# A convolution and LoRA feed-forward kernel: first taps loaded in two pieces, one weight remainder moved from VectorE to GpSimd, and the order of table steps, splits and last products changed

### What does this kernel compute?

```python
kernel = 2.0 * einsum('hn,hnl->hl', Cs, exp(dtA[:, :, None] * arange(L))).real
y = irfft(rfft(u_m, 2 * L) * rfft(kernel, 2 * L))[..., :L] + u_m * D[:, None]
y = y * mask[:, None, :]                       # here u = x: 128 x 32 x 512
z = einsum('bth,erh->bter', y, A[active])
alpha = softmax(log(prior + EPS) + y @ W_router.T + router_b)
out = x + y @ W_base.T + b_base + einsum('bteo,bte->bto', (z @ B) * SCALING, alpha)
```

### What does the change do?

- The load of head 0's taps becomes two: columns 0-127, then 128-511. ScalarE rounds the first block as soon as it is there. TensorE runs one warm-up product less ahead of the first convolution (`WARM_UP` 1 for 2), and one (`FILL`) behind the three products of the first block.
- `w_lo` of block 3 is made by GpSimd, no longer by VectorE; GpSimd's last powers of the decays of heads 8-15 (4, 8, 16) come behind `t_lo` of head 1.
- VectorE makes the fine turns and offset of heads 8-15 ahead of `t_lo` of head 0, `t_lo` of head 1 ahead of the mask of head 0, the fine whole part behind that mask, and the fine rest behind `c_lo` of head 0. ScalarE's fine sines of that batch move into step 1.
- In step 9 ScalarE splits head 10 behind the softmax of head 7, not ahead of it, as in step 2. GpSimd's work for heads 16-31 starts one head later.
- At the end, the sum of head 29 is made in two halves around `c_lo` of head 31, and TensorE runs block 2 of bank 0 of head 30 ahead of bank 1 of head 31.

```diff
-WARM_UP, EARLY = 2, 9
+WARM_UP, FILL, EARLY = 1, 1, 9
@@ sync
-            load_t(0, 0)
+            row = kpad[0:1, :]
+            sp.dma_start(t_raw[:, 0, 0:P], bass.AP(row.tensor, row.offset + 1, [[1, P], [1, P]])).then_inc(
+                first_block_loaded, 16)
+            sp.dma_start(t_raw[:, 0, P:], bass.AP(row.tensor, row.offset + 1 + P, [[1, P], [1, L - P]])).then_inc(
+                t_loaded[0], 16)
             load_t(1, 1)
...
+                    if not inner and s == H:
+                        sp.wait_ge(half_out, 1)
                     sp.dma_start(o_to, o_sb[:, q]).then_inc(stored[q], 16)
@@ gpsimd
             split_u(1, 1)
+            pool.wait_ge(w_hi_ready, J)
+            P_.tensor_tensor(w_lo[:, J - 1, 0:L], w_raw[:, J - 1], w_hi[:, J - 1, 0:L].bitcast(f32), ALU.subtract).then_inc(w_ready, 1)
+            pool.wait_ge(t_lo_ready, 2)
             done = decays(*BATCHES[1], done, (4, 8, 16))
-            pool.wait_ge(t_lo_ready, 2)
...
-                if not inner and h == 4:
+                if not inner and h == 5:
                     coarse_turns(slice(*BATCHES[2])).then_inc(pool_step, 1)
@@ scalar
             coarse_angles(8, 15)
+            act.wait_ge(first_block_loaded, 16)
+            A.activation(t_hi[:, 0, 0:P], t_raw[:, 0, 0:P], ACT.Copy).then_inc(first_block_hi, 1)
             act.wait_ge(t_loaded[0], 16)
-            A.activation(t_hi[:, 0, 0:P], t_raw[:, 0, 0:P], ACT.Copy).then_inc(first_block_hi, 1)
             A.activation(t_hi[:, 0, P:], t_raw[:, 0, P:], ACT.Copy).then_inc(t_hi_ready, 1)
...
             coarse_angles(15, 16)
-            fine_sines(1)
...
-                behind = not inner and s == 2
+                behind = not inner and s in (2, 9)
                 if not inner and s == 1:
                     act.wait_ge(conv_done, 1)
                     split_u(2, q, 32)
+                    fine_sines(1)
@@ vector
-            for j in range(J):
+            for j in range(J - 1):
                 dve.wait_ge(w_hi_ready, j + 1)
                 V.tensor_tensor(w_lo[:, j, 0:L], w_raw[:, j], w_hi[:, j, 0:L].bitcast(f32), ALU.subtract).then_inc(w_ready, 1)
+            table_step = [did(fine_turns(late))]
+            after(table_step[0])
+            table_step[0] = did(fine_offset(late))
             dve.wait_ge(first_block_hi, 1)
...
-            t_f = did(fine_turns(late))
-            after(t_f)
-            t_f = did(fine_offset(late))
-            after(t_f)
-            t_f = did(fine_whole(late))
-            after(t_f)
-            fine_rest(late).then_inc(ang_ready, 1)
-            table_step = [0]
+            dve.wait_ge(t_hi_ready, 2)
+            V.tensor_tensor(t_lo[:, 1], t_raw[:, 1], t_hi[:, 1].bitcast(f32), ALU.subtract).then_inc(t_lo_ready, 1)
...
+                def late_half(a):
+                    h = H - 3
+                    cols = slice(a * HALF, (a + 1) * HALF)
+                    if a:
+                        dve.wait_ge(lora_done, h + 1)
+                        dve.wait_ge(x_loaded[p], 16 * ((h - p) // 2 + 1))
+                        dve.wait_ge(stored[p], 16 * ((h - p) // 2))
+                    V.tensor_tensor(o_sb[:, p, cols], ffn_ps[:, p, a, 0:HALF], x_sb[:, p, cols],
+                                    ALU.add).then_inc(half_out if a else out_ready, 1)
...
                     if not inner and s == 0:
-                        dve.wait_ge(t_hi_ready, 2)
-                        V.tensor_tensor(t_lo[:, 1], t_raw[:, 1], t_hi[:, 1].bitcast(f32), ALU.subtract).then_inc(t_lo_ready, 1)
+                        after(table_step[0])
+                        table_step[0] = did(fine_whole(late))
...
                     if not inner and s == H - 1:
-                        residual(H - 3, p)
+                        late_half(1)
                     dve.wait_ge(c_hi_ready, s + 1)
                     V.tensor_tensor(c_lo[:, p], conv_ps[:, p], c_hi[:, p].bitcast(f32), ALU.subtract).then_inc(c_lo_ready, 1)
+                    if not inner and s == H - 1:
+                        late_half(0)
+                    if not inner and s == 0:
+                        after(table_step[0])
+                        fine_rest(late).then_inc(ang_ready, 1)
@@ tensor
                 part(t_lo, u_hi, 0, start=False, stop=False)
+                warm_up(FILL)
                 pe.wait_ge(t_hi_ready, 1)
...
-                    if inner or h >= 2:
+                    if not inner and h == H - 1:
+                        pe.wait_ge(half_out, 1)
+                    elif inner or h >= 2:
                         pe.wait_ge(out_ready, h - 1)
+                elif not inner and h == H - 1:
+                    pe.wait_ge(out_ready, h - 1)
...
                 if not inner and s == H:
+                    ffn(s - 2, p, 0, range(2, 3), inner)
                     ffn(s - 1, q, 1, range(J), inner)
                     turn_z(s - 2, p, inner)
-                    ffn(s - 2, p, 0, range(2, J), inner)
+                    ffn(s - 2, p, 0, range(3, J), inner)
```

More of the change, by code:

```diff
@@ L188, in s4d_lora_ffn @@
         coarse_ready, late_coarse_ready = sem("coarse_ready"), sem("late_coarse_ready")
-        first_block_hi, first_block_lo = sem("first_block_hi"), sem("first_block_lo")
+        first_block_loaded, first_block_hi, first_block_lo = (
+            sem("first_block_loaded"), sem("first_block_hi"), sem("first_block_lo"))
         pick_ready, picked, pick_used = sem("pick_ready"), sem("picked"), sem("pick_used")
@@ L210, in s4d_lora_ffn @@
             sem("zt_done"), sem("zt_ready"), sem("lora_done"), sem("out_ready"))
+        half_out = sem("half_out")
         block = ctx.enter_context(nc.Block())
@@ L419, in split @@
                 split_t(h, p)
-                if not inner and h == 4:
+                if not inner and h == 5:
                     coarse_turns(slice(*BATCHES[2])).then_inc(pool_step, 1)
                     pool_done[0] += 1
-                if not inner and h == 5:
+                if not inner and h == 6:
                     pool.wait_ge(pool_step, pool_done[0])
                     coarse_offset(slice(*BATCHES[2])).then_inc(late_coarse_ready, 1)
-                if not inner and h == 6:
+                if not inner and h == 7:
                     pool_done[0] = decays(*BATCHES[2], pool_done[0], (1, 2, 4))
-                if not inner and h == 7:
+                if not inner and h == 8:
                     pool_done[0] = decays(*BATCHES[2], pool_done[0], (8,))
-                if not inner and h == 8:
+                if not inner and h == 9:
                     pool_done[0] = decays(*BATCHES[2], pool_done[0], (16,))
```

### What does the profiler show before the change?

How to read it: one execution, slowest core, us unless ns; L and a number is a source line. 1 busy time by engine, 2 the same in 40 slices (tenths; PEclk the granted TensorE clock), 3 DMA queues, 4 the chain that set the end, 5 groups by cost and what they waited for, 6 DMA issues and landing times.

```text
span 194.6 us, 4403 instructions
## 1 busy us (share of the span) xinstructions
PE 181.9 (93%) x1326; PEld 172.0 (88%) x1326; DVE 144.0 (74%) x441; ACT 100.4 (52%) x294; POOL 92.6 (48%) x102
## 2 busy tenths in 40 slices
PE   0489899999999999999999999999999999999993
PEld 0358799999999989999999999999999999999982
DVE  4999798888888589856677766667666666677753
ACT  2779576344556965444444455544545544444331
POOL 5548256667665345434555555544444444555000
PEclk9999999999999999999999999999999999999999
DMA  3932483729756557649666666666666666643333
GB/s 96 258 153 78 142 272 92 201 95 272 267 197 201 197 163 216 190 139 298 199 200 190 198 187 205 207 190 189 211 216 216 211 209 184 219 148 111 109 108 108
DMA packets 21017, 35.73 MB, mean 184 GB/s; under 512 B 3546, under 2 KB 4346, under 8 KB 20876
## 3 DMA queue, kind: packets, MB, share of 16 engines
q1 hardware_dynamic: 21004, 35.57, 58.7%
HBM read 27.09 MB, written 8.47 MB: 183 GB/s over the span
## 4 chain that ended last, share of the span: by engine, by line
PE 80%; DVE 9%; DMA 4%; ACT 3%; issue 2%; DVEq 0%; ACTq 0%; SPq 0%
PE ffn_ps L985 48%; PE conv_ps L971 24%; PE ffn_ps L1008 4%; PE zt_ps L999 2%; PE pick_ps L966 2%; DMA t_raw<-kpad 2%; DMA kpad<-k_sb 1%; DMA modes<-modes_in 1%; DVE ex_q L580 1%; ACT L459 1%; ACT c_hi L538 1%; DVE conv_ps L837 0%; DVE o_sb L789 0%; PE zt_ps L905 0%; DVE t_lo L841 0%
## 5 line engine op out<-in xcount | busy, mean ns | idle before, releaser
L985 PE MATMUL ffn_ps<-w_hi,c_hi 128*128 128x256 f32 (+1 forms) x256 | 78.4, 306 | 0.3 <-issue 0.3
L386 POOL TENSOR_TENSOR u_split<-u_raw,u_split 128x512 fp32r<-128x512 f32 x31 | 40.5, 1306 | 74.8 <-ACT u_split L450 74.7
L985 PE MATMUL ffn_ps<-w_hi,c_lo 128*128 128x256 f32 (+1 forms) x256 | 74.1, 289 | 0.0
L985 PE MATMUL ffn_ps<-w_lo,c_hi 128*128 128x256 f32 (+1 forms) x256 | 73.6, 288 | 0.0
L985 PEld LDWEIGHTS ffn_ps<-w_hi,c_hi 128*128 128x128 f32 x256 | 48.2, 188 | 0.8 <-issue 0.5
L985 PEld LDWEIGHTS ffn_ps<-w_lo,c_hi 128*128 128x128 f32 x256 | 48.4, 189 | 0.0
L985 PEld LDWEIGHTS ffn_ps<-w_hi,c_lo 128*128 128x128 f32 x256 | 48.1, 188 | 0.0
L888 DVE TENSOR_TENSOR c_lo<-conv_ps,c_hi 128x512 fp32r<-128x512 f32 x32 | 22.1, 691 | 24.9 <-ACT c_hi L538 24.6
L390 POOL TENSOR_TENSOR t_lo<-t_raw,t_hi 128x512 fp32r<-128x512 f32 x30 | 38.9, 1295 | 0.9 <-ACT t_hi L454 0.9
L971 PE MATMUL conv_ps<-u_split,t_hi 128*128 128x256 f32 (+3 forms) x190 | 38.2, 337 | 0.0
L971 PEld LDWEIGHTS conv_ps<-u_split,t_hi 128*128 128x128 f32 x190 | 31.0, 189 | 2.8
(11 more groups left out here) (142 smaller groups left out, 210.8 us busy)
## 6 DMA issues: line engine op xcount, KB each, us to landing
u_raw<-u_in SPq DMA_DIRECT2D x32, 256.0 KB, 3.4
t_raw<-kpad SPq DMA_DIRECT2D x32, 256.0 KB, 3.7
x_sb<-x_in SPq DMA_DIRECT2D x32, 256.0 KB, 3.2
out<-o_sb SPq DMA_DIRECT2D x31, 256.0 KB, 2.1
w_raw<-wt_in SPq DMA_DIRECT2D x1, 1024.0 KB, 7.0
lb<-lb_in SPq DMA_DIRECT2D x1, 256.0 KB
la<-la_in SPq DMA_DIRECT2D x1, 256.0 KB
out<-o_sb SPq DMA_DIRECT2D x2, 128.0 KB, 1.8
```

What stands on the lines that cost most here:

```text
L386: P_.tensor_tensor(u_lo[:, p], u_raw[:, p], u_hi[:, p].bitcast(f32), ALU.subtract).then_inc(u_lo_ready, 1)
L985: mm = nc.tensor.matmul(ffn_ps[:, p, bank, 0:cols.stop - cols.start], cc[:, p, j * P:(j + 1) * P], w[:, j, cols], start=(n == 0 and j == 0 ...
```

### What were the times without the change?

| | |
|---|---|
| median of 3 executions | 196.23 us (196.19 to 196.46) |
| the profiled execution, its own time | 196.39 us |
| its span in the trace | 194.6 us |
| TensorE busy | 181.9 us (93%) |
| VectorE / ScalarE / GpSimd busy | 144.0 / 100.4 / 92.6 us |
| TensorE idle from 183.0 to the end | 3.5 of 11.6 us |
| granted TensorE clock | 1.00 |

### Faster or slower?

The edit hardly moved the run time (-0.16%).

The changed kernel takes 0.9984 of the time of the kernel before (95% interval 0.9978 to 0.999). On the median of 196.39 us that the kernel before had in the same runs, this is 0.31 us less, or 196.1 us (the median of its own executions is 196.15). The ratios leave out the few executions of either kernel that took about 200 us at a granted clock of 0.97. The forecast was 195.4 us, 0.83 us less than 196.23, with a range from 195.0 to 195.9; the measured time lies above it.

A forecast was written before the change was run, and what follows sets the result against it. The prediction took TensorE to bound the kernel nearly throughout, busy 181.9 of 194.6 us. Its terms summed as 196.23 - 0.55 (start) - 0.30 (head 7) - 0 (end) = 195.4 us, range 195.0 to 195.9.

The forecast's parts named there:

- The step that failed: Table steps and powers pushed back on VectorE and GpSimd: many us of slack, so nothing in the sum.
- The start: Head 0, up to the first ffn product: mask at about 22.65 instead of 23.22, c_lo 0.55 us earlier.
- The reason given for the gain: Head 0's start: first-block products run during the load wait, and VectorE no longer makes four table steps before the mask.
- The softmax of head 7: TensorE's 0.30 us wait for z_rows goes once the split of head 10 moves behind the softmax: -0.30 us.
- The end: Last head: three products fill the 0.32 us gap before bank 1 but are missing later; softmax chain sets the end: 0.
- The contrary case: Start: two-piece load delays head 1's taps about 1 us, mask to first ffn slip, ending at 196.8 us; slower 0.04.

### Why was the prediction right in direction and too large?

**The main cause of the missing gain is a subtraction of VectorE that ran beside GpSimd.** The change puts the fine rest of heads 8-15 (`ang_f - sin_f`, both in SBUF) behind `c_lo` of head 0 and ahead of the mask of head 1. There it took 1.52 us where it had taken 0.43: it began at 24.97 with GpSimd's `u_lo` of head 2 running from 24.93 to 26.22, and ended at 26.49. Counted from the first `ffn` product, the mask and `c_hi` of head 1 and the table load of head 0's softmax came 1.15 to 1.17 us later than before, and up to head 4 TensorE lost 0.41 us against before. With the same subtraction at the same place, but its second input in PSUM, it took 0.41 us beside the same GpSimd instruction, TensorE reached head 4 0.62 us sooner, and the kernel took 0.9953 of the time before (0.994 to 0.9965), 195.5 us, in place of 0.9984. This is close to the 195.4 us that were predicted, but in part by luck: 0.21 of the 0.62 us was lost in the kernel before too (14.14 us from the first `ffn` product to head 4, 13.93 with the PSUM input), and the prediction did not count on it.

The Trainium skill, "SBUF — State Buffer", section "Who interferes with whom", states that a VectorE instruction with two SBUF inputs contends with a GpSimd instruction that reads SBUF, as its second input comes through a read interface that the two engines share. The traces agree: 1.52 us with two SBUF inputs, 0.41 with one.

**The step that failed** was that the table steps pushed back "have many us of slack", and so were put at nothing in the sum. That is true of when their results are needed, but VectorE takes work in order, and each of them stands ahead of a mask. Their length depends on the place too: before the change the fine rest ran while GpSimd was idle (from 22.43 to 25.20) and took 0.43 us. The kernel before had a row to warn: a multiplication of `sin_f` by `coef`, 128 x 256, took 1.30 us there while GpSimd ran. In place of the nothing in the sum, the runs showed 0.41 us lost up to head 4.

**The start** was forecast at -0.55 us and gave -0.38 in the trace after (from the first `k_sb` to the first `ffn` product 10.67 us for 11.05). Of three other traces with the same start two have 10.67 and one has 10.95, so single traces put the gain between 0.10 and 0.38. On the clock of the trace before (0.17 us less, by `k_sb`), the last block of head 0's `t_lo` ended at 21.74, as forecast (21.7), but the mask of head 0 came at 22.83 and not at 22.65. Two things reached it together. Head 1's taps, now third in the queue, were rounded at 21.63 for 21.23, 0.23 us later counted from `k_sb`, and `t_lo` of head 1, put ahead of the mask, ended at 22.99 in the trace after, with the mask at 23.00. And the last product of head 0's convolution started at 22.64, 0.36 us before the mask, which is the distance at which the mask follows that product when VectorE sits idle for it (23.12 and 23.48, with the load in one piece). The reason given for the gain was half wrong too: with the load put back into one piece and all moved table steps kept, the distance was 11.15 us and the ratio 1.003 (1.0004 to 1.0056; without three executions at a granted clock of 0.988, 1.0005). Computing the first block early is what gives the gain; freeing VectorE alone did not, though 0.22 us of those 11.15 is the warm-up product that the change adds behind the first block.

**The softmax of head 7** was forecast at -0.30 us. The wait went, and gave 0.45 us between heads 9 and 10. The next head gave back 0.24. ScalarE's split of head 10 now comes later, so GpSimd's work fed by it does too, and its `t_lo` of head 11 began as late as 73.34. The subtraction of 32 columns that makes `z_rows` (two SBUF inputs again) took 1.03 us beside it, for 0.40. With this one order put back, both numbers returned (5.68 and 5.20 us between the heads, 0.39 us for the subtraction). A net of -0.21 us.

**The end** was forecast at 0 and gave about -0.11 us (10.07 us from the last far product to the last sum; 10.18 before, and 10.21 with the old end put back into the changed kernel; one trace each, and the ratios do not tell the two ends apart). The forecast filled a gap of 0.32 us ahead of bank 1 of the last head with three products. But the products on either side of that gap started 0.60 us apart, where products without a wait start 0.12 us apart. So 0.48 us was free, and three products take 0.36. Bank 1 could use the difference because its `c_lo`, now with only half of the sum of head 29 ahead of it, ended 4.85 us behind the far product for 5.12 before: bank 1 began at 5.11 for 5.22. The rest was right: the last `z_rows` product waits now, and the softmax chain sets the end.

**The contrary case**, that a late load of head 1's taps makes the kernel slower, did occur in part (0.23 us where about 1 us was named), but the early first block outweighed it. Sum of what was measured along the trace: -0.38 + 0.41 + 0.01 - 0.45 + 0.24 - 0.04 - 0.11 = -0.32 us, and by the clock -0.31.

Some things stay open. The fine turns, 1.36 us for 0.28, ran beside GpSimd's added `w_lo` block and held the first block's `t_lo` until 20.62, while its `t_hi` was there at 20.05; the start was the same 10.67 us in the kernel with the PSUM input, where the fine turns took 1.36 us too, but what the start would be without that delay wasn't tried. Nor was the `t_lo` of head 1 behind the mask, or the start without the added warm-up product.

### What carries over to other kernels?

Where a change moves work between VectorE and GpSimd or in their order, price every VectorE instruction with two SBUF inputs by what GpSimd does at that moment: here 0.43 us became 1.52. Where such an instruction stands ahead of the next link of the pipeline, one input in free PSUM columns can take the collision away: here the kernel took 0.3% less time, and the step that writes to PSUM 0.42 us, for 0.43 with its output in SBUF at the same place (beside GpSimd, and 0.29 in the kernel before). And work that ScalarE puts off to let another chain go first puts off the GpSimd work behind it, so look one head further for what that will meet.

### What did the runs show of the hardware?

- Blocked time is shown as busy time. VectorE's busy sum rose by 1.9 us although work was taken from it, and no wait is recorded ahead of the 1.52 us subtraction, and ahead of the 1.03 us one only the 0.30 us for ScalarE that the short one of 0.40 us has too (0.29); only their durations, and their ends 0.27 and 0.05 us behind GpSimd's, tell.
- GpSimd pays as well: its `w_lo` block, begun while VectorE made its third `w_lo`, took 1.72 us, where blocks of that size (`u_lo`, `t_lo`) take 1.28 to 1.30 in most rows.
- A first block of 128 columns was rounded 2.86 us behind the issue of its load (16.88 to 19.74), the whole of 512 columns 3.72 us (16.71 to 20.43). The 384 columns of the second load were rounded 3.54 us behind its issue (17.25 to 20.79), and 3.88 us in another trace of the same load.
- The idle time shown ahead of a product understates what TensorE loses. At head 7 it was 0.30 us, and the stretch became 0.45 us shorter when it went; a product of 256 columns is shown for 0.28 us, but the next one starts 0.12 us behind it.
